# Two state-space layers on Trainium2: an early store for the first B rows, and the column projections taken in other periods

## The edit

Four edits, the same in both layers.

- The row directions' B and C rows are copied out of P_b between the two halves of VectorE's first delta*u product. The two B rows that pair 1 needs get a store of their own (`first_b`) ahead of the large one, and their load waits for that store alone; the other loads are issued after this one has landed.
- The copy of P_b's first half into `parts` goes from ScalarE to VectorE, behind `scale_late(0)`.
- The decay of pair 2's second scan goes behind ScalarE's Softplus block and its two table loads.
- The column product is made twice on TensorE, in the steps j = 2 and 6 of its loop (before: once, at j = 0), each time behind the first sums of the step. A step j of TensorE's loop runs beside period j + 2 of the other engines. ScalarE copies its first half in period 4 and its second in period 8 (before: both in period 2). What follows them, the second store, `second_part(1)`, `turn_rows` and `take_b(1)`, comes 6 pairs later than before.

```diff
@@ -48,6 +48,7 @@
 EPS = 1e-5
 PAIR_STEPS = 8
 SKIP_PAIRS = (8, 10)
+HIGH_AT, ROWS_AT = 2, 6
 BLOCKS = (1, 3, 2, 0)
 FOLDED = HALF + 256
 TURNED = tuple(range(0, PAIRS, 2))
@@ -157,6 +158,7 @@
         pick = sb("pick", [3 * 32, E3, 128], BF16)
         pick_bc = sb("pick_bc", [128, 2 * MS, 128], F32R)
         bc_rows = sb("bc_rows", [C, L])
+        first_b = nc.dram_tensor("first_b", (LAYERS, 2, L), F32, kind="Internal").ap()
         bc_store = nc.dram_tensor("bc_store", (LAYERS, 2, 4 * NS, L), F32, kind="Internal").ap()
         b_turned = sb("b_turned", [128, 2, TB * 2 * NS])
 
@@ -331,7 +333,7 @@
         act_tap, pool_tap = flag("act_tap", 2 * ACT_TAPS), flag("pool_tap", 2 * (ACT_TAPS - 1))
         conv_mm, u_ready, col_ready = flag("conv_mm", 2), flag("u_ready", 2), flag("col_ready")
         pick_out = flag("pick_out")
-        proj_mm, part_row, part_col = flag("proj_mm", 2), flag("part_row"), flag("part_col")
+        proj_mm, part_row, part_col = flag("proj_mm", 3), flag("part_row"), flag("part_col")
         dt_mm = flag("dt_mm", KD + 1)
         part_two = flag("part_two", 2)
         bc_copied, bc_written = flag("bc_copied", 2), flag("bc_written", 32)
@@ -345,6 +347,7 @@
         du_mm, du_act = flag("du_mm", KD + 1), flag("du_act", KD)
         scaled, scaled_half, drive_turned = flag("scaled", PAIRS // 2), flag("scaled_half", 3), flag("drive_turned", PAIRS)
 
+        first_written = flag("first_written", 16)
         c_mm, slot_in = flag("c_mm", PAIRS // 2), [flag(f"slot_in_{i}") for i in range(3)]
         pool_multiplied = flag("pool_multiplied", PAIRS // 2)
         pool_last = flag("pool_last")
@@ -475,7 +478,7 @@
 
                     load, (kind, j) = t * LOADS + i, ROW_LOADS[i]
                     kk, m = divmod(j, MS)
-                    if (kind, j) in (("B", 1), ("B", 2 * MS + 1)):
+                    if (kind, j) in (("C", 0), ("B", 2 * MS + 1)):
                         sp.wait_ge(bc_written.sem, bc_written.at(t, 16 * (kk // 2 + 1)))
                     if load >= 3:
                         sp.wait_ge(*used(load - 3))
@@ -484,6 +487,21 @@
                         sp.dma_start(slots[load % 3][rows], row.unsqueeze(0).broadcast_to([DH, L])).then_inc(
                             slot_in[load % 3].sem, 16)
 
+                def store_first():
+
+                    sp.wait_ge(bc_copied.sem, bc_copied.at(t, 1))
+                    sp.dma_start(first_b[t], bc_rows[1:MS + 2:MS]).then_inc(first_written.sem, 16)
+
+                def load_first():
+
+                    load = t * LOADS
+                    sp.wait_ge(first_written.sem, first_written.at(t))
+                    if t:
+                        sp.wait_ge(*used(load - 3))
+                    for q, rows in enumerate((lower, upper)):
+                        row = first_b[t, q].unsqueeze(0).broadcast_to([DH, L])
+                        sp.dma_start(slots[load % 3][rows], row).then_inc(slot_in[load % 3].sem, 16)
+
                 def spread_steps(kk):
 
                     g, i = t * KD + kk, kk % 2
@@ -513,16 +531,20 @@
                     sp.wait_ge(du_mm.sem, du_mm.at(t, kk + 2))
                     sp.dma_start(du_high[lower, kk % 2, :], du_high[upper, kk % 2, :]).then_inc(high_du.sem, 16)
 
+                store_first()
                 store_rows(0)
+                load_first()
+                sp.wait_ge(*landed(t * LOADS))
                 for i in range(LOADS):
-                    load_rows(i)
+                    if i:
+                        load_rows(i)
                     if t == 0 and 4 <= i < 4 + LATE_LOADS:
                         at = TURN_COLS + (i - 4) * LATE_COLS
                         late = slice(at, min(at + LATE_COLS, SHARED_COLS))
                         sp.dma_start(SW[:, late], shared_w[:, late]).then_inc(late_in.sem, 16)
                     if t == 0 and i == 4 + LATE_LOADS:
                         sp.dma_start(pick[:], select_w).then_inc(late_in.sem, 16)
-                    if i == 7:
+                    if i == ROWS_AT + 7:
                         store_rows(1)
                     kind, j = ROW_LOADS[i]
                     kk, m = divmod(j, MS)
@@ -642,8 +664,8 @@
                     if j + 3 < PAIRS:
                         drive(j + 3, 0)
                         drive(j + 3, 1)
-                    if j == 2:
-                        pool.wait_ge(drive_out.sem, drive_out.at(t, 6))
+                    if j == ROWS_AT + 2:
+                        pool.wait_ge(drive_out.sem, drive_out.at(t, 4 + j))
                         second_part(1)
                         pool.wait_ge(part_two.sem, part_two.at(t))
                 last_times_c()
@@ -814,15 +836,12 @@
 
                 first = t * PAIRS
                 decay_of(0, 0)
-                act.wait_ge(proj_mm.sem, proj_mm.at(t, 1))
-                nc.scalar.copy(parts[0:64, 0, :], P_b[0:64]).then_inc(part_row.sem, 1)
                 decay_of(0, 1)
                 act.wait_ge(scaled_half.sem, scaled_half.at(t, 2))
                 nc.scalar.copy(du_turned, image(P_y[:])).then_inc(du_act.sem, 1)
                 decay_of(1, 0)
                 decay_of(2, 0)
                 decay_of(1, 1)
-                decay_of(2, 1)
                 nc.scalar.preload_act_table_set("softplus")
                 take_step(1)
                 take_step(2)
@@ -831,12 +850,13 @@
                 scale_du(first + 2, 0, TB).then_inc(scaled.sem, 1)
                 take_step(3)
                 nc.scalar.preload_act_table_set("natural_log_exp_and_others")
+                decay_of(2, 1)
                 for j in TURNED[1:]:
                     kk, m = divmod(j, MS)
 
                     more, turns = j + 2 < PAIRS, m == MS - 2
-                    late = j in (4, MS + 2, 2 * MS + 2)
-                    if j == 4:
+                    late = j in (2, 4, MS + 2, 2 * MS + 2)
+                    if j == ROWS_AT + 4:
                         take_b(1)
                     if more and turns:
                         act.wait_ge(du_mm.sem, du_mm.at(t, kk + 3))
@@ -845,23 +865,21 @@
                         act.wait_ge(drive_turned.sem, nth_unit(2 * (first + j) + 1))
                         scale_du(first + j + 2, 0, 6)
                     decay_of(j + 1, 0)
-                    if j == 2:
+                    if j == HIGH_AT + 2:
+                        act.wait_ge(proj_mm.sem, proj_mm.at(t, 2))
+                        nc.scalar.copy(parts[0:64, 1, :], P_c[0:64]).then_inc(part_col.sem, 1)
+                    if j == ROWS_AT + 2:
+                        act.wait_ge(bc_written.sem, bc_written.at(t, 16))
+                        act.wait_ge(part_two.sem, part_two.at(t, 1))
                         act.wait_ge(proj_mm.sem, proj_mm.at(t))
-                        nc.scalar.copy(parts[0:64, 1, :], P_c[0:64]).then_inc(part_col.sem, 1)
-                    if j == 2:
-                        decay_of(j + 1, 1)
+                        nc.scalar.copy(bc_rows[:], P_c[64:128]).then_inc(bc_copied.sem, 1)
                     if more:
                         if turns:
                             act.wait_ge(du_act.sem, du_act.at(t, kk + 2))
                         if turns or late:
                             act.wait_ge(drive_turned.sem, nth_unit(2 * (first + j) + 1))
                         scale_du(first + j + 2, *((0, 4) if turns or late else (6, 10)))
-                    if j != 2:
-                        decay_of(j + 1, 1)
-                    if j == 2:
-                        act.wait_ge(bc_written.sem, bc_written.at(t, 16))
-                        act.wait_ge(part_two.sem, part_two.at(t, 1))
-                        nc.scalar.copy(bc_rows[:], P_c[64:128]).then_inc(bc_copied.sem, 1)
+                    decay_of(j + 1, 1)
                     if more:
                         scale_du(first + j + 2, 4 if turns or late else 10, 2 * TB).then_inc(scaled.sem, 1)
                         decay_of(j + 2, 0)
@@ -1096,14 +1114,15 @@
                 if t:
                     dve.wait_ge(drive_out.sem, drive_out.at(t - 1))
                 for h, part in enumerate(halves):
+                    if h:
+                        dve.wait_ge(proj_mm.sem, proj_mm.at(t, 1))
+                        if t:
+                            dve.wait_ge(bc_written.sem, bc_written.at(t - 1))
+                            dve.wait_ge(part_two.sem, part_two.at(t - 1))
+                        nc.vector.tensor_copy(bc_rows[:], P_b[64:128]).then_inc(bc_copied.sem, 1)
                     dve.wait_ge(delta_out.sem, delta_out.at(t, h + 1))
                     nc.vector.tensor_tensor(du_high[:, 0, part], delta[:, 0, part], u_row[:, part],
                                             ALU.mult).then_inc(du_dve.sem, 1)
-                dve.wait_ge(proj_mm.sem, proj_mm.at(t, 1))
-                if t:
-                    dve.wait_ge(bc_written.sem, bc_written.at(t - 1))
-                    dve.wait_ge(part_two.sem, part_two.at(t - 1))
```

(12 more changed lines are left out.)

## The computation

```python
xs = jnp.stack([x_row, x_col, x_row[..., ::-1], x_col[..., ::-1]], axis=1)
x_dbl = jnp.einsum('bkdl,kcd->bkcl', xs, x_proj_w)
dts, Bs, Cs = jnp.split(x_dbl, [DT_RANK, DT_RANK + D_STATE], axis=2)
dts = jnp.einsum('bkrl,kdr->bkdl', dts, dt_proj_w)
delta = jax.nn.softplus(dts + dt_proj_b[None, :, :, None])
...
def step(h, inp):
    ut, dt, bt, ct = inp
    dA = jnp.exp(dt[..., None] * A)
    h = dA * h + dt[..., None] * bt[:, :, None, :] * ut[..., None]
    y = jnp.sum(h * ct[:, :, None, :], axis=-1)
    return (h, y)
...
for i in range(DEPTH):      # two layers
    x = _vss_block(x, *(p[i] for p in params))
```

## The kernel as it stood

| what | value |
|---|---|
| time, median of 3 | 658.76 us (658.47 to 659.76) |
| the profiled execution's own time | 657.93 us |
| its span | 656.1 us |
| busy PE / DVE / ACT / POOL | 540.5 / 533.3 / 488.3 / 379.1 us |
| chain that ended last, by engine | PE 39%, ACT 39%, DVE 15%, issue 4%, POOL 2% |
| ACT 128x128 scalings (L789) | 464 of 388 ns |
| DVE scans (L1139) | 128 of 2260 to 2282 ns |

### Profiler output for the unedited kernel

The page is one execution under the profiler, slowest core; times in us unless marked ns, Lnnn a source line. Parts: engine busy times, 40 slices in busy tenths (PEclk is TensorE's granted clock), DMA queues, the critical chain, the costliest instruction groups (busy, mean ns, idle before and its releaser), DMA issues.

```text
span 656.1 us, 7574 instructions; the slowest of 8 cores (652.9 to 656.1 us)
## 1 busy us (share of the span) xinstructions
PE 540.5 (82%) x2603; PEld 283.2 (43%) x2603; DVE 533.3 (81%) x566; ACT 488.3 (74%) x873; POOL 379.1 (58%) x188
## 2 busy tenths in 40 slices
PE   8988786768878987886777786899899898888986
PEld 3533343425333343343343433335598643333463
DVE  3789999999999587999999999974542665889745
ACT  5898878787985489887978899531366755999952
POOL 3799989789888268998988989823053000000000
PEclk9988897897898998889889799895989899989999
DMA  7157765846532005374463563200000050000000
GB/s 235 29 151 190 182 164 150 212 119 161 128 99 62 1 3 142 104 177 122 126 161 96 132 158 97 64 0 1 0 1 1 2 161 0 1 1 1 1 1 8
DMA packets 18325, 56.53 MB, mean 86 GB/s; under 512 B 3272, under 2 KB 5960, under 8 KB 18160
## 3 DMA queue, kind: packets, MB, share of 16 engines
q1 hardware_dynamic: 18288, 56.06, 33.1%
HBM read 45.40 MB, written 1.21 MB: 71 GB/s over the span
## 4 chain that ended last, share of the span: by engine, by line
PE 39%; ACT 39%; DVE 15%; issue 4%; POOL 2%; DVEq 0%; POOLq 0%; ACTq 0%
ACT fourth L789 16%; DVE prod L1139 6%; PE P_b L1579 5%; PE P_m L1579 4%; DVE state L1139 4%; ACT P_b L811 3%; ACT P_m L811 3%; PE P_y L1463 3%; PE P_y L1832 2%; PE P_y L1877 2%; ACT spare L811 2%; ACT delta L1012 2%; PE P_c L1463 2%; PE P_b L1533 2%; ACT soft L1012 2%
## 5 line engine op out<-in xcount | busy, mean ns | idle before, releaser
L789 ACT ACTIVATE fourth<-padded,b_turned 128x128 f32<-128x128 f32 x464 | 143.0, 388 | 11.8 <-PE P_b L1579 11.8
L605 POOL TENSOR_TENSOR prod<-prod,spare 128x1024 f32<-128x1024 f32 x44 | 103.1, 2364 | 16.4 <-DVE prod L1139 16.2
L1579 PE MATMUL P_m<-shared_weights,fourth 128*128 128x128 f32 x256 | 43.7, 325 | 59.9 <-ACT fourth L789 59.9
L1139 DVE TENSOR_TENSOR_SCAN prod<-spare,P_m 128x1024 f32<-128x1024 f32 x32 | 73.0, 2282 | 8.9 <-ACT spare L811 5.5
L1139 DVE TENSOR_TENSOR_SCAN state<-P_m,fourth 128x1024 f32<-128x1024 f32 x32 | 72.7, 2273 | 5.1 <-issue 2.8
L1463 PE MATMUL P_y<-state,shared_weights 128*64 128x512 f32 x256 | 68.4, 656 | 9.8 <-DVE state L1149 8.4
L1579 PEld LDWEIGHTS P_m<-shared_weights,fourth 128*128 128x128 f32 x256 | 34.8, 166 | 88.5 <-ACT fourth L789 82.0
L1139 DVE TENSOR_TENSOR_SCAN state<-P_b,nrm 128x1024 f32<-128x1024 f32 x32 | 72.6, 2269 | 0.0
L1139 DVE TENSOR_TENSOR_SCAN prod<-spare,P_b 128x1024 f32<-128x1024 f32 x32 | 72.3, 2260 | 0.0
L1149 DVE TENSOR_TENSOR state<-state,P_c 128x1024 f32<-128x1024 f32 x60 | 69.8, 1206 | 0.6 <-PE P_c L1463 0.6
L1463 PE MATMUL P_y<-prod,shared_weights 128*64 128x512 f32 x256 | 60.5, 593 | 0.0
(11 more groups left out here) (357 smaller groups left out, 1106.0 us busy)
## 6 DMA issues: line engine op xcount, KB each, us to landing
spare<-bc_store SPq DMA_DIRECT2D x88, 256.0 KB, 4.0
fourth<-bc_store SPq DMA_DIRECT2D x44, 256.0 KB, 4.0
soft<-soft SPq DMA_DIRECT2D x18, 256.0 KB, 5.2
shared_weights<-in_shared_w SPq DMA_DIRECT2D x15, 239.5 KB, 4.9
lqhk<-delta SPq DMA_DIRECT2D x12, 256.0 KB, 5.2
delta<-gate_store SPq DMA_DIRECT2D x4, 512.0 KB, 8.7
delta<-delta SPq DMA_DIRECT2D x6, 256.0 KB, 6.5
delta<-in_pick_w SPq DMA_DIRECT2D x1, 1024.0 KB, 10.5
```

What stands on the lines that cost most here:

```text
L605: last = nc.gpsimd.tensor_tensor(place(pair, dh), place(pair, dh), slots[load % 3], ALU.mult)
L789: last = nc.scalar.activation(to, du, ACT.Identity, scale=b_turned[:, kk // 2, n:n + 1])
L1139: nc.vector.tensor_tensor_scan(place(pair, dh)[:, back], decay[:, back], drive[:, back], 0.0, ALU.mult, ALU.add).then_inc(scanned.sem, 1)
L1579: last = nc.tensor.transpose((P_m, P_b)[dh][:, b * 128:b * 128 + 128], turned_drive[:, dh, b * 128:b * 128 + 128], sw("ident"))
```

## On the chip

The kernel now needs 0.9% more time.

The changed kernel takes 664.26 us against 659.25 us for the kernel before: ratio 1.009, 95% interval 1.0075 to 1.0104. (The ratio and its interval are worked out over the executions; the two medians alone give 1.0076.) It is slower by 5.0 us, and the forecast was 660.2 us with a range to 662.5.

The account below looks back on a forecast made before the run. VectorE's scans were taken to set the pace, with ScalarE making them wait. 6.4 us paid in periods 4 and 8 less 4.9 gained gave 1.5 us slower, 660.2 us, range 656.5 to 662.5.

Parts of the forecast that it names:

- Direction and mechanism: Periods 4 and 8: copies moved there, not removed, each behind a 1.88 us product; slower by over 0.2%, chance 0.46.
- The gains: Early periods: 2.4 us in layer 0, 2.7 in layer 1, less 0.2 for the moved decay: 4.9 us.
- The price of period 8: ScalarE waits 0.84 us for the product and copies for 1.0, with no slack behind: about 1.8 us.
- The price of period 4: The ScalarE copy behind its product costs about 1.4 us, less than in period 8 since some slack remains.
- The other side: TensorE runs sums sooner, copies find products ready, each costs about 0.5 us: 655.9 us; faster by over 0.2%, chance 0.25.

## Afterwards

### Why the prediction was wrong

**The main cause.** VectorE's scans are counted in pairs, and a period is the time of two pairs: period 4 is that of pairs 4 and 5. The change made the kernel slower because it put two ScalarE copies, each waiting for a column product (the matmul that makes the B and C rows of the column directions) that TensorE does behind a period's first sums (the matmuls that add up the states), ahead of a decay, the factor exp(delta * A), that VectorE's next scan needs. In the trace after, those scans wait 9.0 us for that decay; before they waited 0.0. Two separate moves show it: with only the products put ahead of the sums the kernel took 657.41 us, and with only the copies put behind the decay 657.08 us, against 664.26 for the change; neither takes any work away. The Trainium skill ("PSUM — Partial Sum Buffer", Engine vs sequencer instructions) says that ScalarE's queue is strictly first in, first out. The trace agrees: ScalarE idles 3.06 us ahead of the copy while four scalings and the decay stand behind it in its program, and moving the copy behind the decay takes 7.2 us off.

**Direction and mechanism: right.** The forecast said slower, by copies that are moved and not removed, onto a stretch where the chain runs through ScalarE, each behind a product. It gave this side a chance of 0.46, and its size was off: 1.5 us forecast, 5.0 measured.

**The gains: right in sum, in part by luck.** The forecast gave 4.9 us up to pair 4 of both layers: 2.4 in layer 0, 2.7 in layer 1, less 0.2. (Layer 1's own terms, 1.6 and 1.3, make 2.9, so the 0.2 for the moved decay is taken off twice.) Measured on the scans, as the mean of the cores, were 1.70 in layer 0 and 3.05 in layer 1, 4.8 together: too much was forecast for the one and too little for the other. Of it 2.6 us were to come from the copies leaving period 2, and with the column part alone (the product made twice, the copies in periods 4 and 8) the gain there was 1.39 + 1.39 = 2.8. The rest the forecast gave to the early store and the moved decay, as if the parts simply added. They don't: with the early store, the copy put on VectorE and the moved decay, but the column product and its copies as before, the kernel took 659.64 us, 0.15% more than before, since the moved decay falls into period 2, where ScalarE then still has both copies. On top of the column part these early edits do help: that part alone took 1.28% more than the kernel before, the full change 0.9%. Up to pair 4 they then bring 0.31 us in layer 0, where 1.1 was forecast, and 1.66 in layer 1, where 1.6 was forecast for the early store.

**The price of period 8: right as a mean only.** Forecast were 1.8 us a layer, for a wait of 0.84 and a copy of 1.0 with no slack behind them. The stretch from pair 8 to pair 10 grew by 1.84 us in layer 0 (11.13 to 12.97) and 1.97 in layer 1 (11.00 to 12.97). But this is a mean of two cases, and no core shows it: where the copy waited 0.99 us, in ten of sixteen (eight cores, two layers), the stretch took 12.35 to 12.36 us, and where it waited 2.01 to 2.18, in six, 13.99 to 14.00. So luck has a part in it.

**The price of period 4: this step failed.** Forecast were 1.4 us a layer, from the times of period 8 less some slack. The stretch from pair 4 to pair 6 grew from 11.07 to 14.60 us in layer 0 and from 11.18 to 14.58 in layer 1: 3.53 and 3.40, so 6.93 in place of 2.8. And period 6, for which nothing was forecast, grew by 0.50 and 0.25. All together 6.93 + 3.81 + 0.75 = 11.5 us paid in place of 6.4.

What was missed is when the product ends. In period 8 of layer 0 it ended 4.6 us after the period's first scan began (85.41 to 89.97); in period 4 it ended 6.5 us after (58.56 to 65.02). The transposes and sums that TensorE does ahead of it ran slower there. The windows of the trace after, with columns window, us, busy us of PE, PEld, DVE, ACT and POOL, granted TensorE clock (1.00 is 2.4 GHz), DMA share, GB/s:

```profile
53.00:56.50 3.50, 0.00 (x0) 0.00 (x0) 3.50 (x3) 3.50 (x13) 3.50 (x3) 0.85 0.74 217
56.50:60.10 3.60, 3.60 (x16) 3.27 (x16) 3.41 (x3) 2.03 (x2) 3.60 (x2) 0.50 0.79 91
60.10:63.05 2.95, 2.95 (x10) 0.78 (x9) 2.93 (x2) 1.12 (x1) 2.95 (x2) 0.63 0.94 191
63.05:65.05 2.00, 2.00 (x8) 0.76 (x8) 1.76 (x1) 0.00 (x0) 2.00 (x2) 1.00 0.97 194
```

TensorE has nothing to do from 53.0 to 56.5; in the transposes behind that the granted clock is 0.50, the 1.2 GHz level, and in the sums 0.63. So eight transposes take 1.97 us (1.09 in period 8), and the sums 3.01 us (1.94 in period 8). The forecast took its durations from a period at full clock and carried them to one where most of the work ahead of the product ran at the half clock. An estimate from period 8's durations says what that is worth: with its 1.90 us for the sixteen transposes, 1.87 for the sums and 1.98 for the product, counted from the transposes' start at 56.50, the product would have ended at 62.25, and ScalarE, free at 62.00, would have waited about 0.3 us and not 3.06. The trace before already has a granted clock of 0.64 in the transposes at the same place, so this could have been seen:

```profile
57.70:61.00 3.30, 3.30 (x21) 3.11 (x21) 2.27 (x2) 1.60 (x2) 3.22 (x2) 0.64 0.67 165
```

A second part of the miss is that gains and prices were added as if they stood apart. With the column part alone, period 4 grew by 2.06 and 1.99 us, not far from the 1.4 forecast, and ScalarE's copy there waited 0.59 to 1.37 us. With the early edits as well it waited 2.17 to 3.10. TensorE's transposes began 2.64 to 3.51 us ahead of the period's first scan with the column part alone, and only 1.72 to 2.07 us ahead with the whole change. The likely reason, argued from the programs' order and not tried by itself: the decay that was moved into period 2, and the `2` that the diff adds to `late`, put ScalarE's scalings for the next pair later, and the transposes wait for these. How the miss divides between this and the clock stays open.

**The other side did not come.** The forecast's way to a faster kernel, at 655.9 us, was that the copies would find their products ready. In the changed kernel they waited 0.99 us or more on all eight cores.

What was not tried: a run that holds TensorE's clock up in period 4, which would show how much of the 3.06 us is the clock's; the 0.3 us above is an estimate.

### What to carry to other kernels

Where an engine works in order, an instruction with an uncertain wait belongs behind the work that others are waiting for: the kernel took 664.26 us with the copies ahead of a decay and 657.08 us with them behind it. When work is moved from one period to another, price it with rows of the period that it goes to, at the clock that period has, not with rows of a faster one. And gains at two places of one chain don't add: here the early store, the copy on VectorE and the moved decay took 659.64 us by themselves, no less than the kernel before, and paid only once the copies had left period 2.

### What was not expected of the hardware

The same step runs at two speeds. In the stretch from pair 8 to pair 10 of the changed kernel's profiled execution, on its slowest core, TensorE's first sums took 1.94 us in layer 0 and 3.04 us in layer 1 with the same instructions. ScalarE's wait for the product behind the sums was then 0.99 or about 2.1 us, and over the eight cores and both layers ten of sixteen waits were 0.99 and six 2.01 to 2.18. Ahead of the transposes TensorE had been idle 2.62 us in both cases, but the granted clock behind it was 1.00 in one and 0.76 and then 0.62 in the other (columns: window, us, busy us of PE, PEld, DVE, ACT and POOL, granted clock, DMA share, GB/s):

```profile
84.20:86.10 1.90, 1.88 (x16) 1.73 (x16) 1.68 (x2) 1.90 (x2) 0.68 (x1) 1.00 0.81 175
86.10:88.00 1.90, 1.90 (x10) 0.50 (x9) 1.90 (x2) 1.90 (x7) 1.85 (x2) 1.00 0.07 22
...
300.00:302.40 2.40, 2.40 (x18) 2.07 (x18) 2.18 (x2) 1.98 (x2) 1.46 (x1) 0.76 0.12 24
302.40:305.35 2.95, 2.95 (x9) 0.76 (x8) 2.95 (x2) 2.86 (x7) 1.78 (x1) 0.62 0.69 178
```

The rows show no difference in the idle time just ahead, so what decides between the two stays open here.
